# Both expert stages rebuilt: gates multiply between the two layers, one transposed sum, features padded to 128 rows

## The chip, the cores and the metric

One core of a Trainium2 chip runs the whole model in one launch. The metric is device time in microseconds (us), lower is better. The engines are TensorE (PE in the rows, PEld for its weight loads), VectorE (DVE), ScalarE (ACT), GpSimd (POOL) and SyncE (SP, which here only issues transfers). Each has its own instruction queue and waits on semaphores.

## What is computed

The reference is a tower of four layers on 2 x 1024 tokens with 64 features. Each layer adds an attention part and a feed-forward part to `h`. The change concerns the feed-forward parts of layers 2 and 3, both mixtures of experts with two experts chosen per token. `L2` has 4 experts with a hidden width of 128, `L3` has 8 with a hidden width of 64, so both have 512 hidden units in all.

```python
# L2_ffn (its gates come from graph attention scores, softmax over the two best)
out = jnp.zeros_like(x)
for ei in range(NUM_EXPERTS):                      # 4
    g = jnp.where(topk_i == ei, w, 0.0).sum(-1)
    hh = jax.nn.gelu(x @ W1[ei] + b1[ei], approximate=False)
    out = out + g[..., None] * (hh @ W2[ei] + b2[ei])

# L3_ffn (its gates come from a softmax router)
out = tokens
for e in range(E):                                 # 8
    h = jax.nn.gelu(tokens @ w1[e] + b1[e], approximate=False)
    y = h @ w2[e] + b2[e]
    out = out + combine[:, e:e + 1] * y
```

## The kernel before

The program is a list of stages, each a `Stage` with its own tiles and semaphores. A stage ends with a barrier of all engines, so nothing of one stage overlaps the next. The order on each engine is written out by hand. Tokens lie as 16 tiles of 128 (`NT`). `h` is [128 tokens, 16, 64], and `xT` holds the normalised features transposed: 64 feature rows and one row of ones for the bias, by 2048 tokens. `normalise` writes its 64 rows anew ahead of each part.

`run_experts` (L1171) is called twice. For the 4 experts of `graph_ffn` (named moe4, `per_group` 1) it follows `graph_route`. For the 8 experts of `experts_eight` (moe8, `per_group` 2) it follows a router block and is the last stage of work. The trace shows the tiles of both as `moe_...`, so they are told apart by time. What it does:

- SP loads the weights of the stage (L1198 to L1200) once the stage has begun, and PE waits for them (L1204).
- First layer: `hidden(k)` makes, for 512 tokens, four banks of 128 hidden units (L1210). ACT applies Gelu to each bank (L1236). The stationary operand and `xT` have 65 rows.
- Second layer: for every tile of 128 tokens PE makes one product of 64 columns for each expert (L1224), with the hidden units as stationary operand.
- VectorE adds the bias (L1247), multiplies by the gate (L1252), sums over the experts (L1254) and adds to `h` (L1255), tile by tile. For moe8 it also adds `xn` to `h` at the end (L1257).

An f32 product is two instructions in the trace (32 products of the first layer, 64 instructions); a transpose or a bf16 product is one. Other operations that the prediction takes as prices: L825 (a field sum, 128 rows by 512 columns, f32, in bursts), L833 (a transpose from 64 rows back to tokens), L1809 (a product with 64 rows by 512 columns), L690 (a product with a one-hot moving operand), L2585, L2589 and L2561 (the product keys: an f32, a bf16 and an f32 product of 512 columns in turn), L139 and L123 (`normalise`: transposes into PSUM and their copy out), L2532 (bf16 transposes) and L131 (an ACT copy out of PSUM).

## Time and profile before

| | |
|---|---|
| time, median of 3 runs | 4292.23 us (4290.97 to 4296.44) |
| the profiled execution, its own time | 4288.88 us |
| its span, first to last instruction | 4286.8 us |
| mean granted clock of TensorE | 0.797 of 2.4 GHz |
| PE busy over the span | 3475.2 us (81%) |
| DVE / ACT / POOL busy | 3121.5 / 1704.0 / 1701.2 us |

The page cuts the span into 40 slices of 107 us and gives the busy share of every engine and the granted clock in tenths (9 stands for 90% or more). The two expert stages lie in the last three slices. Busy shares over the whole span say little about them, since the stages are separated by barriers: each has to be read from its own stretch. A busy PE is not at its peak, because the instructions are pipelined and their shown durations overlap; what counts is the distance from one start to the next.

### The profile page before, as it was taken

To read this page: it belongs to the slowest core of one execution; us is meant where nothing else is said; L and a number is where in the kernel's file an instruction comes from. 1 tells how busy PE (TensorE), PEld (TensorE's weight loads), DVE (VectorE), ACT (ScalarE), POOL (GpSimd) and SP (SyncE) were. 2 spreads that over 40 slices of the span, in tenths; PEclk is the share of its full clock that TensorE was granted. 3 is DMA by queue.
4 is the path that set the end of the run, shared out by engine and by line. 5 is a ranking of instruction groups with operands and counts; after the bars stand their busy time and mean duration, and the time that the engine had idled before them with its cause. 6 is when DMAs were issued, how large, how long until landed. Compare 5 with 4: busy or idle time off the path is not lost. (4 is left out here: it accounts for less than half of the span.)

```text
span 4286.8 us, 46127 instructions
## 1 busy us (share of the span) xinstructions
PE 3475.2 (81%) x13870; PEld 2074.9 (48%) x13871; DVE 3121.5 (73%) x7474; ACT 1704.0 (40%) x3290; POOL 1701.2 (40%) x1361
## 2 busy tenths in 40 slices
PE   4455799748899998999999999967278888888776
PEld 2223444433444444554444445545167767766664
DVE  4995888658999993329999633269788778887265
ACT  3873533203454553435454534210033433443311
POOL 0000377513767774726777752000043333443100
PEclk7785799859999998999999989967555555555555
DMA  0002000011222221102222210000000000000000
GB/s 25 0 0 61 20 0 0 7 48 41 66 71 69 78 73 39 49 20 64 75 76 74 82 45 20 0 27 0 15 1 0 0 0 0 0 0 0 4 8 10
DMA packets 68781, 125.46 MB, mean 29 GB/s; under 512 B 31156, under 2 KB 32886, under 8 KB 66936
## 3 DMA queue, kind: packets, MB, share of 16 engines
q0 software_dynamic: 32768, 67.17, 5.6%
q1 hardware_dynamic: 35832, 56.18, 4.6%
q8 instruction: 76, 1.25, 0.1%
q14 instruction: 105, 0.86, 0.1%
HBM read 122.75 MB, written 0.52 MB: 29 GB/s over the span
## 5 line engine op out<-in xcount | busy, mean ns | idle before, releaser
L2500 POOL DMA_INDIRECT pkm_got<-in_pk_rows,pkm_rows x1024 | 1075.7, 1050 | 623.1 <-issue 306.7
L2028 POOL TENSOR_TENSOR gat_e<-gat_e,gat_cnt 128x2048 f32<-128x2048 f32 x64 | 351.5, 5493 | 1047.2 <-DVE gat_e L2052 1047.2
L2794 ACT ACTIVATE pkm_e_now<-pkm_ps_l 128x512 f32<-128x512 f32 x512 | 305.4, 597 | 604.7 <-PE pkm_ps_l L2585 549.1
L2585 PE MATMUL pkm_ps_l<-pkm_simT,pkm_pick 128*128 128x512 f32 x1024 | 541.0, 610 | 1.2 <-DVE pkm_y_now L3146 0.7
L1975 PE MATMUL gat_ps_a<-graph_feat,gat_turned 128*128 128x5 f32 x2048 | 431.0, 339 | 133.2 <-ACT gat_turned L2012 133.2
L2561 PE MATMUL pkm_ps_kv<-pkm_w_now,pkm_table 128*128 128x512 f32 x1024 | 526.0, 595 | 2.1 <-DVE pkm_w_now L3124 2.1
L1975 PEld LDWEIGHTS gat_ps_a<-graph_feat,gat_turned 128*128 128x128 f32 x2048 | 431.5, 315 | 161.1 <-ACT gat_turned L2012 160.3
L3124 DVE SCALAR_TENSOR_TENSOR pkm_w_now<-pkm_ps_m,pkm_e_now 128x512 f32<-128x512 f32 x512 | 348.9, 681 | 108.5 <-PE pkm_ps_kv L2561 96.1
L3137 DVE TENSOR_REDUCE pkm_mx<-pkm_ps_m 128x1 f32<-128x128 f32 (+7 forms) x128 | 97.0, 758 | 354.1 <-PE pkm_ps_m L2627 354.1
L1070 PE MATMUL treeo_ps<-tree_w,treeo_x_now 128*128 128x512 bf16 x1536 | 333.9, 381 | 4.5 <-ACT treeo_x_now L1079 4.5
L2775 ACT ACTIVATE pkm_got<-pkm_got,pkm_weight 128x128 f32<-128x128 f32 x1024 | 324.9, 392 | 1.7 <-DMA pkm_got<-in_pk_rows,pkm_rows 1.5
L2012 ACT COPY gat_turned<-gat_ps_t 128x512 f32<-128x512 f32 x256 | 147.4, 582 | 435.5 <-PE gat_ps_t L1961 435.5
L1129 DVE COPY_PREDICATED treeo_chosen<-tree_path,treeo_ps 128x512 f32<-128x512 uint16 x416 | 278.8, 733 | 35.7 <-PE treeo_ps L1070 35.7
L2561 PEld LDWEIGHTS pkm_ps_kv<-pkm_w_now,pkm_table 128*128 128x128 f32 x1024 | 195.6, 191 | 170.4 <-issue 137.2
L2585 PEld LDWEIGHTS pkm_ps_l<-pkm_simT,pkm_pick 128*128 128x128 f32 x1024 | 180.2, 192 | 168.3 <-issue 144.3
L1961 PE MATMUL gat_ps_t<-ident,gat_e 128*128 128x128 f32 x1024 | 238.8, 394 | 9.0 <-POOL gat_e L2028 9.0
L1070 PEld LDWEIGHTS treeo_ps<-tree_w,treeo_x_now 128*128 128x128 bf16 x1536 | 150.7, 98 | 187.3 <-DVEq L1105 4.7
L825 PE MATMUL field_ps<-field_bell,field_amp 128*128 128x512 f32 x256 | 125.6, 654 | 140.6 <-DVE field_amp L773 140.6
L2589 PE MATMUL pkm_ps_m<-pkm_rankT,pkm_pick_sign 128*128 128x512 bf16 x512 | 195.8, 382 | 19.3 <-DVE pkm_w_now L3124 18.7
L2121 DVE CUSTOM_DVE_ANT_0 gat_seen<-graph_a_src,gat_work 128x2048 f32<-128x2048 f32 x64 | 209.5, 3274 | 1.5
L1961 PEld LDWEIGHTS gat_ps_t<-ident,gat_e 128*128 128x128 f32 x1024 | 203.1, 231 | 9.1 <-POOL gat_e L2028 9.1
L1996 ACT ACTIVATE gat_e<-gat_seen,gat_bias 128x2048 f32<-128x2048 f32 x64 | 128.3, 2004 | 152.9 <-DVE gat_bias L2128 152.9
(666 smaller groups left out, 6151.6 us busy)
## 6 DMA issues: line engine op xcount, KB each, us to landing
pkm_table<-in_pk_table SPq DMA_DIRECT2D x128, 256.0 KB, 2.7
pkm_got<-in_pk_rows,pkm_rows POOLq DMA_INDIRECT x1024
gate_raw<-in_tree_w SPq DMA_DIRECT2D x16, 512.0 KB, 7.8
pkm_pick<-in_pk_pick SPq DMA_DIRECT2D x1, 2048.0 KB
conv_ids<-in_ids SPq DMA_DIRECT2D x2, 512.0 KB, 5.9
emb_pos<-in_positions SPq DMA_DIRECT2D x1, 1024.0 KB
keys_src<-in_edges SPq DMA_DIRECT2D x1, 1024.0 KB
keys_dst<-in_edges SPq DMA_DIRECT2D x1, 1024.0 KB
```

The costliest lines, as they stand in the source:

```text
L1070: mm = pe.matmul(ps[n % BANKS][:, :], x_now[:, par, k // 2, :], w_parts[:, k, c * WIDE:(c + 1) * WIDE], start=(k == 0), stop=(k == 2))
L1129: v.copy_predicated(chosen[:, par, level(c), :, :], spread(path), bank).then_inc(weighed, 1)
L1961: mm = pe.transpose(ps_t[q % 2][:, j, :], e1[:, hd, c:c + P], ident[:, :])
L1975: mm = pe.matmul(ps_as[r][:, hd * 8:hd * 8 + GE + 1], turned[:, q % 2, j, :], feat[:, u, hd, :], start=(u == 0), stop=(u == NT - 1))
L2028: g.tensor_tensor(e1[:, hd, :], e2[:, hd % 2, :], cnt[:, r, :], ALU.mult).then_inc(weighted, 1)
L2121: after(v.tensor_tensor_reduce(out=seen[:, hd, :], in0=a_src[:, hd, :], in1=hide[:, :], scale=1.0, scalar=NEG, op0=ALU.add, op1=ALU.max, a ...
L2500: g.indirect_dma_start(got[:, q % GOT_RING, k, :], None, d["pk_rows"], bass.IndirectOffsetOnAxis(ap=rows[:, r, i, k:k + 1].bitcast(U32), a ...
L2561: pe.matmul(ps_kv[:, seg % 2, :], table[:, n // PIECE % RING, n % PIECE, :], w_now[:, n % 2, :], start=(c == 0), stop=(c == CHUNKS - 1)).t ...
L2585: pe.matmul(ps_l[:, n % 2, :], pick[:, c, :], simT[:, u % 2, hh, :], start=True, stop=True).then_inc(l_made, 1)
L2775: op = a.activation(got[:, slot, k, :], got[:, slot, k, :], ACT.Copy, scale=weight[:, g % 2, 2 * t + hh, k:k + 1])
L2794: a.activation(e_now[:, n % 2, :], ps_l[:, n % 2, :], ACT.Exp).then_inc(exp_done, 1)
L3124: v.scalar_tensor_tensor(w_now[:, n % 2, :], ps_m[:, n % 2, :], RANK_BASE, e_now[:, n % 2, :], ALU.is_gt, ALU.mult).then_inc(w_done, 1)
```

## The change

- Each group of 128 hidden units is multiplied, between the layers, by the gates of its experts. For that the gates are transposed: once as bf16 in three parts that add up to the f32 value (`parts`, `gT`), once as f32 (`gT32`). A bf16 product with a constant 0/1 matrix `spread` copies the gates to the 128 rows of a group's hidden units (`gate`), and VectorE multiplies Gelu's result by it (`scaled_hid`).
- The second layer then has its weights as stationary operand, and all four groups and the bias (`b2` times `gT32`) add up in one bank `ps_o`, features by 512 tokens. ACT copies it out (`keep_output`), four transposes turn it back to tokens (`turn_back`), and VectorE adds it to `h` (`add_back`).
- `xT` has 128 rows, with rows 65 to 127 zero; `w1` is padded in the same way. One memset at the program's begin is new.
- The stage's weights and `spread` are loaded in the stage ahead, during the routing; the routing's last engine waits for them.

PE, the expert stage of moe4 (names begin with `moe4_`: `ps_h` first layer, `ps_y` second layer), before:

```order
L1210 MATMUL moe4_ps_h3<-xT,moe4_w1 128x512
L1224 MATMUL moe4_ps_y0_0<-moe4_w2,moe4_hid 128x64 x4
L1224 MATMUL moe4_ps_y1_0<-moe4_w2,moe4_hid 128x64 x4
L1224 MATMUL moe4_ps_y0_0<-moe4_w2,moe4_hid 128x64 x4
L1224 MATMUL moe4_ps_y1_0<-moe4_w2,moe4_hid 128x64 x4
L1210 MATMUL moe4_ps_h0<-xT,moe4_w1 128x512
```

The first layer of 512 tokens came as one block and the second as 16 short products (32 in moe8). The same engine now, in the head of the stage (`ps_t` and `ps_o` take the transposed gates, `ps_g` the spread ones):

```order
L1228 MATMUL moe4_ps_h0<-xT,moe4w_w1 128x512
L1228 MATMUL moe4_ps_h1<-xT,moe4w_w1 128x512
L1228 MATMUL moe4_ps_h2<-xT,moe4w_w1 128x512
L1265 MATMUL moe4_ps_t<-moe4_ident_bf,moe4_parts 12x128 x16
L1272 MATMUL moe4_ps_o<-ident,graph_gates 4x128 x16
L1236 MATMUL moe4_ps_g0<-moe4_gT,moe4_spread_bf 128x512
L1236 MATMUL moe4_ps_g1<-moe4_gT,moe4_spread_bf 128x512
L1236 MATMUL moe4_ps_g0<-moe4_gT,moe4_spread_bf 128x512
L1245 MATMUL moe4_ps_o<-moe4_gT32,moe4w_b2 128x512
L1247 MATMUL moe4_ps_o<-moe4_scaled_hid,moe4w_w2 128x512
```

Three first-layer products, 32 transposes of gates and three spreads stand ahead of the first output. Then PE goes round in a step of hidden, gate, output, with a bias product every fourth step and a turn back from n = 8 on:

```order
L1228 MATMUL moe4_ps_h0<-xT,moe4w_w1 128x512
L1236 MATMUL moe4_ps_g0<-moe4_gT,moe4_spread_bf 128x512
L1245 MATMUL moe4_ps_o<-moe4_gT32,moe4w_b2 128x512
L1247 MATMUL moe4_ps_o<-moe4_scaled_hid,moe4w_w2 128x512
L1228 MATMUL moe4_ps_h1<-xT,moe4w_w1 128x512
L1236 MATMUL moe4_ps_g1<-moe4_gT,moe4_spread_bf 128x512
L1247 MATMUL moe4_ps_o<-moe4_scaled_hid,moe4w_w2 128x512
L1228 MATMUL moe4_ps_h2<-xT,moe4w_w1 128x512
L1236 MATMUL moe4_ps_g0<-moe4_gT,moe4_spread_bf 128x512
L1247 MATMUL moe4_ps_o<-moe4_scaled_hid,moe4w_w2 128x512
L1255 MATMUL moe4_ps_t<-ident,moe4_oT 128x64 x4
```

The short products are gone, and every product of the loop has 512 columns. The diff, cut to its core:

```diff
+def load_experts(sp, d, name, w, loaded):
+    sp.dma_start(w["w1"][:, :, :], d[f"{name}_w1"]).then_inc(loaded, 16)
+    sp.dma_start(w["w2"][:, :, :], d[f"{name}_w2"]).then_inc(loaded, 16)
+    sp.dma_start(w["b2"][:, :], d[f"{name}_b2"]).then_inc(loaded, 16)
+    sp.dma_start(w["spread"][:, :, :], d[f"{name}_spread"]).then_inc(loaded, 16)
...
+        @block.gpsimd
+        def _(g):
+            g.memset(gT[:, :], 0.0).then_inc(gT_cleared, 1)
+            g.tensor_copy(ident_bf[:, :], ident[:, :])
+            g.tensor_copy(spread[:, :, :], w["spread"][:, :, :]).then_inc(idents_ready, 1)
...
+            def hidden(n):
+                if n >= 3:
+                    pe.wait_ge(hid_kept, n - 2)
+                k, g = n // GROUPS, n % GROUPS
+                pe.matmul(ps_h[n % 3][:, :], w1[:, g, :], xT[:, k * 512:k * 512 + 512],
+                          start=True, stop=True).then_inc(hid_made, 1)
+            def gate(n):
+                k, g = n // GROUPS, n % GROUPS
+                pe.wait_ge(gT_kept, k // 2 + 1)
+                if n >= 2:
+                    pe.wait_ge(scaled, n - 1)
+                pe.matmul(ps_g[n % 2][:, :], spread[:, g, :], gT[:, k * 512:k * 512 + 512],
+                          start=True, stop=True).then_inc(g_made, 1)
+            def output(n):
+                k, g = n // GROUPS, n % GROUPS
+                if g == 0:
+                    if k > 0:
+                        pe.wait_ge(o_kept, k)
+                    pe.wait_ge(plain_kept, k + 1)
+                    pe.matmul(ps_o[:, :], b2[:, :], gT32[:, k * 512:k * 512 + 512], start=True, stop=False)
+                pe.wait_ge(scaled, n + 1)
+                mm = pe.matmul(ps_o[:, :], w2[:, g, :], scaled_hid[:, n % 3, :], start=False, stop=(g == GROUPS - 1))
+                mm.then_inc(used, 1)
+            def turn_back(k):
+                pe.wait_ge(o_kept, k + 1)
+                if k >= 2:
+                    pe.wait_ge(added, k - 1)
+                for j in range(4):
+                    mm = pe.transpose(ps_t[:, k % 2, j * D:j * D + D], oT[:, k % 2, j * P:j * P + P], ident[0:D, 0:D])
+                mm.then_inc(back, 1)
             hidden(0)
+            hidden(1)
+            hidden(2)
+            pe.wait_ge(idents_ready, 1)
+            pe.wait_ge(parts_ready, 1)
+            for half in range(2):
+                for t in range(half * TB, half * TB + TB):
+                    mm = pe.transpose(turned[0:3 * E, t * P:t * P + P], parts[:, t, :, :].rearrange("p k e -> p (k e)"),
+                                      ident_bf[:, :])
+                mm.then_inc(turned_ready, 1)
             for k in range(4):
+                if k >= 1:
+                    pe.wait_ge(plain_kept, k)
                 for j in range(4):
+                    mm = pe.transpose(ps_o[0:E, j * P:j * P + P], gates[:, 4 * k + j, :], ident[:, :])
+                mm.then_inc(plain_made, 1)
+            pe.wait_ge(plain_kept, 4)
+            for n in range(N + 2):
+                if 3 <= n < N:
+                    hidden(n)
+                if n < N:
+                    gate(n)
+                if n >= 2:
+                    output(n - 2)
+                if n >= 8 and n % 4 == 0:
+                    if n == 8:
+                        pe.wait_ge(gT_kept, 2)
+                    turn_back((n - 8) // 4)
+            turn_back(N // GROUPS - 1)
...
+            for k in range(4):
+                v.wait_ge(plain_made, k + 1)
+                v.tensor_copy(gT32[:, k * 512:k * 512 + 512], ps_o[0:E, :]).then_inc(plain_kept, 1)
...
+            for n in range(N):
+                v.wait_ge(hid_kept, n + 1)
+                v.wait_ge(g_made, n + 1)
+                if n >= 3:
+                    v.wait_ge(used, n - 2)
+                v.tensor_tensor(scaled_hid[:, n % 3, :], hid[:, n % 4, :], ps_g[n % 2][:, :], ALU.mult).then_inc(scaled, 1)
...
+            load_experts(sp, d, "moe4", experts, experts_loaded)
+            sp.wait_ge(experts_loaded, EXPERT_LOADS)
...
-             "ident": sb("ident", [P, P]), "eps": sb("eps", [P, 1]), "inv_wT": sb("inv_wT", [D, D])}
...
+                v.memset(m["xT"][D:P, :], 0.0).then_inc(loaded, 1)
+                v.wait_ge(loaded, 17)
                 v.memset(m["xT"][D:D + 1, :], 1.0)
```

## Rows read from the trace of the kernel before

**Rows 1.** The page: granted TensorE clock in 40 slices of the span, tenths

```profile
PEclk7785799859999998999999989967555555555555
```

**Rows 2.** Windows, moe4 and moe8: length, busy us (x) per engine, PEclk, DMA share, GB/s

```profile
4048.25:4109.72 61.47, 54.88 (x160) 38.16 (x160) 26.60 (x64) 10.84 (x17) 0.00 (x0) 0.50 0.02 7
...
4207.73:4281.43 73.70, 58.01 (x288) 38.31 (x288) 44.30 (x81) 10.84 (x17) 0.00 (x0) 0.50 0.03 8
```

**Rows 3.** Timeline, moe4: start, us, engine, line, operands, [idle before <- what ended it]

```profile
4047.33 0.22 DVE L2222 TENSOR_TENSOR graph_gates<-graph_gates,route_mean 128x64 f32<-128x64 f32 x1
...
4052.32 14.02 PE L1210 MATMUL moe_ps_h<-xT,moe_w 65*128 65x512 f32 x16 [21.14 <-DMA moe_b<-in_moe_b]
...
4054.43 0.60 ACT L1236 ACTIVATE moe_hid<-moe_ps_h 128x512 f32<-128x512 f32 x1 [4.89 <-PE moe_ps_h L1210]
...
4109.49 0.23 DVE L1255 TENSOR_TENSOR h<-h,moe_total 128x64 f32<-128x64 f32 x1
```

**Rows 4.** Timeline, the last instruction of moe8

```profile
4280.21 1.22 DVE L1257 TENSOR_TENSOR h<-h,xn 128x1024 f32<-128x1024 f32 x1
```

**Rows 5.** Windows for the clock: L1210, L1809, an L825 burst, the idle behind it, L690

```profile
4053.00:4065.00 12.00, 12.00 (x15) 4.72 (x14) 0.00 (x0) 3.91 (x7) 0.00 (x0) 0.50 0.00 0
2888.00:2912.00 24.00, 24.00 (x30) 9.37 (x29) 23.80 (x14) 8.19 (x14) 0.00 (x0) 0.50 0.00 1
118.68:134.94 16.26, 16.26 (x32) 6.86 (x32) 16.12 (x11) 9.90 (x4) 0.00 (x0) 0.86 0.00 1
135.00:140.00 5.00, 0.00 (x0) 0.00 (x0) 4.93 (x5) 5.00 (x5) 0.00 (x0) 1.00 0.00 0
...
24.00:31.00 7.00, 7.00 (x33) 3.16 (x32) 0.00 (x0) 2.06 (x3) 0.00 (x0) 1.00 0.01 2
```

**Rows 6.** Timeline, PE: the last two L825 bursts and the L833 transposes

```profile
273.22 15.80 PE L825 MATMUL field_ps<-field_bell,field_amp 128*128 128x512 f32 x32 [15.02 <-DVE field_amp L773]
304.12 29.43 PE L825 MATMUL field_ps<-field_bell,field_amp 128*128 128x512 f32 x64 [15.11 <-DVE field_amp L773]
333.49 1.68 PE L833 MATMUL field_turned<-ident,field_fieldT 64*128 64x64 f32 x16
```

**Rows 7.** Windows, L2589 alone (PE, PEld): the bf16 products of 100 us

```profile
2400.00:2500.00 100.00, 19.33 (x51) 4.99 (x51) 1.00 0.28 81
```

**Rows 8.** Groups, POOL: line, operands, xcount | busy us, mean ns | idle before

```profile
L1153 POOL MEMSET treeo_chosen<- 128x2048 f32 x16 | 28.9, 1804 | 1.0
...
L2491 POOL CAST pkm_iota<-pkm_e_now 128x1024 bf16<-128x1024 f32 x1 | 1.0, 1036 | 0.1
```

**Rows 9.** Timeline, PE: sixteen bf16 transposes at half clock

```profile
948.04 1.90 PE L2532 MATMUL pkm_ps_x<-pkm_ident_bf,pkm_shared 128*128 128x128 bf16 x16 [15.92 <-DVE pkm_shared L3021]
```

**Rows 10.** Timeline, the transposes of L139 and the copy behind the first four

```profile
4117.53 3.25 PE L139 MATMUL lnwav_banks<-ident,xn 128*64 128x128 f32 x16 [10.34 <-DVE xn L119]
4118.63 0.68 DVE L123 COPY xT<-lnwav_banks 64x512 f32<-64x512 f32 x1 [0.56 <-PE lnwav_banks L139]
```

**Rows 11.** Groups, operations of 512 columns that read PSUM on DVE and ACT

```profile
L1618 DVE TENSOR_TENSOR wav_y<-wav_y,wav_ps 128x512 f32<-128x512 f32 x2 | 1.4, 688 | 7.0 <-PE wav_ps L1486 7.0
...
L131 ACT COPY xT<-lnwav_banks 64x512 f32<-64x512 f32 x2 | 1.2, 578 | 3.8 <-PE lnwav_banks L139 3.8
```

**Rows 12.** Windows, the clock right behind the transposes of rows 10

```profile
4120.80:4123.60 2.80, 1.07 (x7) 0.97 (x8) 0.54 (x3) 0.58 (x1) 0.48 (x9) 1.00 0.01 3
```

**Rows 13.** Groups, DVE: an addition of 256 columns out of PSUM

```profile
L1247 DVE TENSOR_TENSOR moe_y<-moe_ps_y,moe_b 128x256 f32<-128x256 f32 x16 | 6.8, 424 | 33.9 <-PE moe_ps_y L1224 33.5
```

**Rows 14.** Timeline, the program's begin

```profile
1.23 1.76 DVE L3227 MEMSET xT<- 1x2048 f32 x1 [1.09 <-PEq L3326]
```

**Rows 15.** Timeline, the routing ahead of moe4

```profile
4036.15 0.22 DVE L2197 TENSOR_SCALAR route_rden<-graph_agg 128x64 f32<-128x64 f32 x1 [3.72 <-DMA route_order<-in_order]
```

**Rows 16.** Windows, product keys' attention: 128-row products with 64-row and short ones among

```profile
2560.00:2748.00 188.00, 176.43 (x701) 97.04 (x699) 57.90 (x102) 69.41 (x168) 31.25 (x32) 1.00 0.04 12
2748.00:2756.00 8.00, 7.33 (x21) 3.52 (x20) 0.29 (x1) 3.12 (x6) 0.00 (x0) 0.79 0.00 0
```

More of the change, by code:

```diff
@@ L1229, in _, with keep_hidden @@
         @block.scalar
         def _(a):
[L1231 to L1236 removed]
+            def keep_hidden(n):
+                a.wait_ge(hid_made, n + 1)
+                if n >= 4:
+                    a.wait_ge(scaled, n - 3)
+                a.activation(hid[:, n % 4, :], ps_h[n % 3][:, :], ACT.Gelu).then_inc(hid_kept, 1)
@@ new lines, in keep_output @@
+            def keep_output(k):
+                a.wait_ge(used, GROUPS * (k + 1))
+                if k >= 2:
+                    a.wait_ge(back, k - 1)
+                a.copy(oT[:, k % 2, :], ps_o[0:D, :]).then_inc(o_kept, 1)
+            for n in range(3):
+                keep_hidden(n)
+            a.wait_ge(gT_cleared, 1)
+            for half in range(2):
+                a.wait_ge(turned_ready, half + 1)
+                a.copy(gT[0:3 * E, half * S:half * S + S], turned[0:3 * E, half * S:half * S + S]).then_inc(gT_kept, 1)
@@ new lines, in _, with expert_tables @@
+            for n in range(N):
[4 more added lines that the diff above has]
+                v.tensor_tensor(scaled_hid[:, n % 3, :], hid[:, n % 4, :], ps_g[n % 2][:, :], ALU.mult).then_inc(scaled, 1)
+                if n >= 11 and n % 4 == 3:
+                    add_back((n - 11) // 4)
+            for k in (2, 3):
+                add_back(k)
+def expert_tables(per_group):
+    E = GROUPS * per_group
+    spread = np.zeros((P, GROUPS, P), np.float32)
+    for part in range(3):
+        for g in range(GROUPS):
+            for n in range(P):
+                spread[part * E + g * per_group + n * per_group // P, g, n] = 1.0
+    return spread
@@ L1260, in experts_eight, with expert_layouts @@
+def expert_layouts(w1, b1, w2, b2):
+    wide = np.zeros((P, GROUPS, P), np.float32)
+    wide[0:D], wide[D] = w1, b1
+    out = np.zeros((P, GROUPS, P), np.float32)
+    out[:, :, 0:D] = w2
+    bias = np.zeros((b2.shape[0], P), np.float32)
+    bias[:, 0:D] = b2
+    return wide, out, bias
 def experts_eight(nc, m, d):
@@ L1675, in graph_ffn @@
         graph_attention(nc, m, own, d)
-        graph_route(nc, own, d)
-        run_experts(nc, m, d, "moe4", 1, own["gates"], False)
+        with Stage(nc, "moe4w") as outer:
+            experts = expert_weights(outer, 1)
+            graph_route(nc, own, d, experts)
+            run_experts(nc, m, d, "moe4", 1, own["gates"], False, experts)
 def edge_keys(nc, m, own, d):
```

137 lines of the change are left out of this document (60 added, 77 removed).

## The prediction

> **What bounds the kernel now.** I read the page's clock row first: over the last twelve slices TensorE is granted half its clock, 1.2 of 2.4 GHz [rows 1]. Both expert stages lie there. Then the windows of the two stages, since barriers make each a sum of its own: moe4 takes 61.5 us and moe8 73.7 us, each from the moment its engines may start to its last VectorE instruction [rows 2 to 4]. In both, PE is the busiest engine (54.9 of 61.5 us, 58.0 of 73.7 us) and the clock is 0.50 throughout. The timeline of moe4 gives the shape [rows 3]: the gates are done at 4047.55, the stage starts at 4048.25, PE starts at 4052.32 because it waits for the weights (4.1 us), and the end is DVE's last addition at 4109.72. moe8 starts at 4207.73 and ends at 4281.43 [rows 2, 4]. So what the change can touch is 135 us of 4287, and what counts is how long PE needs and at which clock.
>
> Why is the clock low while PE has no idle time? The windows say it [rows 5]. L1210, 65 rows by 512 columns, runs 12 us without a break at 0.50. L1809, 64 rows by 512 columns, runs 24 us without a break at 0.50. L825, the same instruction with 128 rows, begins at 0.50 too, but its 16.26 us have a mean of 0.86: the clock rose to 1.00 on the way. Continuous work of half the rows does not lift it, and with all the rows it does. The change pads the first layer to 128 rows, and its new products have 128 rows as well, the bias and the turn back apart.
>
> The Trainium skill, "TensorE: Matmul & The Clock Gate", Part 1, says that "the default state is throttled, and activity releases the throttle"; it counts how busy PE has been and says nothing of rows. By that rule L1210 and L1809 would have come to full speed, and this trace disagrees (0.50 over 24 us). By the page the padding would also add nothing to the clock; that is the third case below, whose time is worked out there from rows.
>
> **The prices at either clock.** An f32 product is two instructions of 512 columns. At 1.00 one takes 0.426 us, from two bursts that differ by 32 instructions: (29.43 - 15.80) / 32 [rows 6]. At 0.50 sixteen take 14.02 us, 0.88 each with the last one's way out [rows 3]; I take 0.86. The bf16 product of 512 columns: in 100 us of product keys there are 51 to 52 rounds of f32 pair, bf16, f32 pair, so a round is 1.92 us [rows 7]; less 4 x 0.426 that leaves 0.22 us, 0.43 at half clock. That round is the very mix of the new step, and it also shows that changing between f32 and bf16 adds nothing. What a rise of the clock costs: the burst of 16.26 us has (1 - 0.86) x 2 x 16.26 = 4.6 us at half clock, in which half the time is lost, 2.3 us [rows 5].
>
> **The new stage, on PE, from its start.** The list is the same in both stages.
> - Three first-layer products, 6 x 0.86 = 5.2 us, with no wait for weights. They hide POOL's memset and two casts (1.8 and at most 1.04 us [rows 8], and a short one, together about 3 us), DVE's five small operations on gates and, in moe8, the addition of `xn`. If that cover were gone, PE would wait for POOL by its excess.
> - 16 bf16 transposes: 1.9 us [rows 9].
> - 16 f32 transposes in four rounds. Bank `ps_o` is single, so each waits for DVE's copy. Four transposes and the way to DVE take 1.10 us (4117.53 to 4118.63), the copy 0.68, the way back some 0.07: 1.85 x 4 = 7.4 us [rows 10].
> - Gates 0 to 2. `gate(2)` waits for the first multiplication: 0.43, then 0.39 to the next engine (first layer's start 4052.32, two instructions, Gelu at 4054.43 [rows 3]), 0.69 on DVE [rows 11], 0.06 back, 0.43: 2.0 us.
> - That is 16.5 us at half clock. The 7.1 us of dense full-row work at its beginning are longer than the 4.6 us after which the burst's clock was up, and L139's transposes too were followed by a clock of 1.00 [rows 12]. After a burst the clock stayed at 1.00 through 5 us of idle [rows 5]. So I take off 1.2 us, for half of the bf16 transposes and one round, and keep 0 to 3 for the range: 15.3 us.
> - The loop has 13 hidden, 16 outputs and 4 bias products, 33 f32 products or 66 instructions: 66 x 0.426 = 28.1 us. 13 gates more: 2.8 us. Its start is at half clock again, since the rounds of transposes leave PE idle for half of their time: the first bias costs 0.86 us more (it has 4 or 8 rows, so I do not let it count for the rise), then the rise as in a burst, 2.3 us. Together 3.2 us, within 2 to 4.5.
> - 16 transposes back: 16 in 1.68 us, the same form, at full clock [rows 6]: 1.7 us.
> - The tail behind the last output: 0.39 to ACT, its copy 0.58 [rows 11], 0.07 to PE, transposes counted, 0.25 to DVE (as in 1.10 above, less four transposes), its addition 0.42 [rows 13]: 1.7 us.
> - Inside the loop nothing else ends late at full clock: a step is 1.92 us, DVE's multiplication 0.69, Gelu 0.60 [rows 3], both needed a step or two later. The bank `ps_o` is the closest: the bias of the next 512 tokens waits for ACT's copy, 0.39 + 0.58 + 0.07 = 1.04 us, while hidden and gate of that step fill 0.85 + 0.22 = 1.07. I add 0.5 us for such ends.
>
> Sum: 15.3 + 28.1 + 2.8 + 3.2 + 1.7 + 1.7 + 0.5 = 53.3 us. Against 61.5 in moe4 that is -8.2 us, against 73.7 in moe8 -20.4 us. The second layer of moe8 had 256 short instructions where the new one has no more than moe4, which is why the same list gains more there.
>
> The Trainium skill, same page, Part 4, says that transposes do not bring the clock up, because they do not count as busy in the same way. The trace disagrees: right behind L139's 16 transposes the clock is 1.00 [rows 10, 12]. By the page the 1.2 us that I took off would be lost, 2.4 us over both stages.
>
> **Beside the stages.** At the begin, DVE first clears 64 x 2048 of `xT` and then writes the row of ones; a memset of that length takes 1.76 us [rows 14], and the first was on the path already: +1.8 us. The loads move into the routing. Before, three transfers of together 0.40 MB by their shapes took 4.1 us from the stage's start to that of PE; the four new ones, 0.79 MB, take at most twice that, 8.2 us. They are issued behind the routing's own, by 4036.15 at the latest [rows 15], and would have landed by 4044.4, with the routing ending at 4047.55 [rows 3]: hidden by 3 us; if that cover is gone, moe4 starts later by the excess. SP has nothing queued behind that wait but the barrier. They could slow the routing's own transfer, for which DVE waits 3.7 us [rows 15]: 0 to 2 us, and I take 0, as it is issued first. In moe8 they have 20 us. All other stages keep their instructions.
>
> Total: -8.2 - 20.4 + 1.8 = -26.8 us. The profiled span of 4286.8 would be 4260.0. That execution took 4288.88 in all, 2.1 us more than its span and 3.3 less than the median of 4292.23, and carried over to the median the forecast is 4292.2 - 26.8 = 4265.4 us.
>
> **The ways it could go.**
> 1. As summed, 4265 us, 4259 to 4272 with the bounds: 72%.
> 2. The clock rises but falls back. The bias (every fourth step) and the turn back (two steps later) stream few rows. For it: in the product keys, two 64-row products with an idle of 0.7 us between brought the mean to 0.79 over 8 us [rows 16]. Against it: 188 us of a like mix with 64-row and short products in it ran at 1.00 [rows 16]. Three falls a stage cost one rise each: 6 x 1.7 to 2.3 = 10 to 14 us, 4275 to 4280 us. With the preamble's rise missing too, up to 4284: 12%.
> 3. The clock never rises, because half of what the first layer streams is padding with zeros, or because the short transposes break it up. Then each stage is 16.5 + 66 x 0.86 + 13 x 0.43 + 16 x 0.21 + 1.7 + 0.5 = 84.4 us, +22.9 in moe4 and +10.7 in moe8: with the begin 4327.6 us, slower. This is the case on the other side: the new list has more columns to stream than the old one and lives by the clock. Between the two ends lie 62 us, so the sign turns when 43% of the stream's gain from the clock is missing. Against it: L690's moving operand is one-hot, nearly all zeros, and holds 1.00 [rows 5]. 6%.
> 4. The clock is up from the first products on and through the transposes, so that the loop starts at 1.00: 4 us less in each stage, 4257 us: 6%.
> 5. The preamble or the barrier costs more than the rows show (POOL late, loads slow), 2 to 5 us a stage: 4270 to 4276 us: 4%.
>
> **How the numbers follow.** The forecast is the first case, 4265.4 us. The range goes from 4256 (most of case 4) to 4280 (the better part of cases 2 and 5), with some 16 to 18% left out. About 0.2%, 8.6 us, is what a measurement of this kernel can tell from no change. Faster by more (below 4283.6): cases 1, 4, 5 and nearly all of 2, 92%. Within: 3%. Slower: 5%.
>
> **What would show it.** In the windows of the two stages: lengths near 53 us each and alike, and mean clocks near 0.8 instead of 0.50. In the timeline: PE starting with the stage, three products, then a stretch of rounds with DVE copies some 7 us long, then a loop whose steps are 1.92 us apart. DVE and ACT idle for most of the loop, waiting for PE. If steps stay at 3.9 us, the clock's term is wrong; if they are between with the clock at 1.00, a wait that I priced at nothing is there (bank `ps_o` first). The begin 1.8 us later in its first load shows the memset.

## The result and the profile after

The changed kernel takes 4266.8 us (median of four runs, 4256.6 to 4268.0), the kernel before, run on the same chip, 4292.7 us. The ratio is 0.9933, with a 95% interval of 0.9921 to 0.9946. The forecast was 4265.4 us, in a range of 4256 to 4280, and faster.

The profiled execution is the fastest of the four, 4256.57 us with a span of 4254.7, some 10 us below the others. Most of that 10 us is not the change's, as the table below shows.

The page's clock row of the kernel after, to be held against [rows 1]. The last two slices hold moe4 and moe8 and went from 5 to 7; no other slice differs by more than one:

```profile
PEclk7776799859999998999999999967665555555577
```

Windows of the kernel after, columns as in [rows 2]: moe4, then moe8.

```profile
4044.67:4094.99 50.32, 45.34 (x136) 18.55 (x136) 18.09 (x29) 15.06 (x23) 2.59 (x3) 0.93 0.00 0
4199.03:4249.01 49.98, 44.92 (x136) 18.41 (x136) 19.44 (x30) 15.06 (x23) 2.68 (x3) 0.94 0.00 0
```

The two stages went from 61.47 to 50.32 us and from 73.70 to 49.98 us, at a mean clock of 0.93 and 0.94 where it was 0.50. The instruction count of PE fell from 160 to 136 and from 288 to 136. Both stages are alike now, as they have the same list of products.

Around them, windows of the product keys, of the wavelet stage between the two expert stages, and of the routing ahead of moe8; first before, then after:

```profile
896.26:2803.87 1907.61, 1749.30 (x6174) 860.56 (x6174) 1333.83 (x5281) 846.39 (x2073) 1094.99 (x1034) 0.96 0.19 54
4122.07:4180.86 58.79, 40.58 (x218) 36.65 (x218) 35.35 (x65) 8.26 (x17) 0.48 (x9) 0.60 0.00 1
4193.87:4206.81 12.94, 5.64 (x32) 5.58 (x32) 6.08 (x22) 1.59 (x2) 0.00 (x0) 0.56 0.00 1
```

```profile
900.15:2799.40 1899.25, 1741.23 (x6174) 856.87 (x6174) 1334.22 (x5281) 847.15 (x2073) 1097.32 (x1034) 0.96 0.20 54
4107.50:4171.23 63.73, 45.11 (x218) 39.63 (x218) 35.36 (x65) 8.28 (x17) 0.48 (x9) 0.54 0.00 1
4183.84:4198.10 14.26, 6.96 (x32) 6.90 (x32) 6.08 (x22) 1.59 (x2) 0.00 (x0) 0.50 0.00 0
```

The starts and ends of these windows give the whole difference, stretch by stretch, after less before:

| stretch | forecast | measured |
|---|---|---|
| up to the start of the product keys (896.26 to 900.15) | +1.8 | +3.9 |
| product keys | 0 | -8.4 |
| from there to the start of moe4 | 0 | +0.9 |
| moe4 | -8.2 | -11.1 |
| from its end to the start of moe8 | 0 | +6.0 |
| moe8 | -20.4 | -23.7 |
| sum | -26.8 | -32.4 |

Both kernels run the same instructions in the product keys. In the runs shown below, the stage takes 1903.5 us in a second execution of the changed kernel and 1904 to 1908 in all the others. So I count those 8 us as this one execution's. Without them the sum is -24.0, and the difference of the medians is -25.9. In the second execution, against the same one of the kernel before, the rows of the table are +3.4, -4.1, -1.1, -8.1, +7.3 and -23.7, together -26.3: moe4 is as forecast there, and the product keys give half as much.

Timeline of moe4 after, its head, PE, DVE and POOL:

```profile
4044.67 1.80 POOL L1218 MEMSET moe_gT<- 128x2048 bf16 x1 [35.06 <-SPq L45]
...
4044.71 4.45 PE L1228 MATMUL moe_ps_h<-xT,moe4w_w 128*128 128x512 f32 x6 [17.53 <-PEq L48]
4044.71 1.81 DVE L1317 CAST moe_parts<-graph_gates 128x64 bf16<-128x64 f32 x1 [0.73 <-PEq L48]
...
4047.61 0.20 DVE L1321 CAST moe_parts<-moe_left 128x64 bf16<-128x64 f32 x1
...
4049.08 1.06 PE L1265 MATMUL moe_ps_t<-moe_ident_bf,moe_parts 128*12 128x128 bf16 x16
...
4050.07 0.60 PE L1272 MATMUL moe_ps_o<-ident,graph_gates 128*4 128x128 f32 x4
4050.71 0.68 DVE L1326 COPY moe_gT<-moe_ps_o 4x512 f32<-4x512 f32 x1 [2.91 <-PE moe_ps_o L1272]
...
4051.44 0.60 PE L1272 MATMUL moe_ps_o<-ident,graph_gates 128*4 128x128 f32 x4 [0.77 <-DVE moe_gT L1326]
...
4057.20 1.12 PE L1245 MATMUL moe_ps_o<-moe_gT,moe4w_b 4*128 4x512 f32 x2
...
4058.25 2.08 PE L1247 MATMUL moe_ps_o<-moe_scaled_hid,moe4w_w 128*128 128x512 f32 x2
```

PE starts with the stage. No load is waited for, and DVE's and POOL's preparation ends before the first products do. Sixteen bf16 transposes take 1.06 us, and a round of f32 transposes with its copy 1.37 us: the clock was up before them and stayed up. The loop (the first bias) starts 12.5 us into the stage. Then the clock goes down once, as L1247 with 2.08 us shows, for 3.4 us in all.

In moe8 the head is slower: the six instructions of the first three products stay at half clock (5.4 us, where moe4 needs 4.4), and the clock rises within the bf16 transposes, 6.0 us into the stage where it was 3.3 us in moe4.

Windows for the clock of the kernel after: the rounds, the dip behind them, the rest of the moe4 loop, and moe8 from its bf16 transposes to its end:

```profile
4050.10:4056.80 6.70, 2.97 (x19) 1.11 (x18) 3.45 (x6) 1.60 (x2) 0.00 (x0) 1.00 0.00 0
4058.40:4061.50 3.10, 3.10 (x4) 1.17 (x5) 0.00 (x0) 0.00 (x0) 0.00 (x0) 0.50 0.00 0
4062.50:4094.00 31.50, 30.90 (x84) 12.30 (x82) 10.02 (x16) 9.51 (x17) 0.00 (x0) 1.00 0.00 0
4204.50:4248.50 44.00, 39.44 (x131) 16.53 (x130) 14.71 (x23) 12.58 (x20) 0.00 (x0) 0.99 0.00 1
```

In the loop PE is busy for 30.9 of 31.5 us at 1.00, and no dip comes in moe8 once the clock is up.

### The profile page after: what moved, and what is told of

It is laid out like the page before. It is cut to its first block and busy times, and to the rows that moved or that the text cites. A ratio compares the mean times of both kernels' runs of the same rounds, so it can differ in the third digit from the quotient of the medians.

```text
span 4254.7 us, 45764 instructions
## 1 busy us (share of the span) xinstructions
PE 3450.0 (81%) x13694; PEld 2036.1 (48%) x13695; DVE 3089.8 (73%) x7389; ACT 1714.0 (40%) x3302; POOL 1708.8 (40%) x1367
## 5 line engine op out<-in xcount | busy, mean ns | idle before, releaser
L825 PE MATMUL field_ps<-field_bell,field_amp 128*128 128x512 f32 x256 | 124.6, 650 | 141.4 <-DVE field_amp L773 141.4
```

## The experiments

My theory after the result: the padding is what brings the clock up. The new scheme and the early loads shorten the list and take a wait away. Rivals: the scheme alone brings the clock up, or the loads are hidden anyway. A second question was what sets the pace of the new stage, and a third where its clock is lost. Diffs are against the changed kernel unless said.

**The changed kernel once more.**

> The changed kernel once more, for its spread. If the 32 us between the profiled executions are the change's alone, the two expert stages last 50 us each again (clock near 0.9 over them), product keys last 1899 us and the wavelet stage 63.7 us as in the first trace. If a part of it is luck of one execution, the expert stages are the same again within 2 us and the product keys or the wavelet stage differ by several us.

4265.2 us against 4293.4 before, ratio 0.9936 (0.9919 to 0.9953). moe8 takes 49.97 us again; moe4 takes 53.37, for its clock stays down longer, from 11.0 to 21.3 us into the stage. The first two windows lie in the last round and in the pause behind it, the others in the dip and in the rest of the loop:

```profile
4056.50:4057.50 1.00, 0.56 (x4) 0.21 (x4) 0.41 (x1) 0.00 (x0) 0.00 (x0) 1.00 0.00 0
4057.60:4058.20 0.60, 0.00 (x0) 0.13 (x2) 0.17 (x1) 0.00 (x0) 0.00 (x0) 0.50 0.00 0
...
4059.00:4067.00 8.00, 7.62 (x10) 2.85 (x11) 2.18 (x4) 0.60 (x1) 0.00 (x0) 0.50 0.00 0
4068.00:4099.00 31.00, 30.19 (x82) 12.11 (x81) 9.34 (x15) 9.48 (x16) 0.00 (x0) 1.00 0.00 1
```

The same program, two executions, 3 us apart in one stage: the dip lasts 3.4 us in one and 10.3 in the other, so its length is a matter of the execution. Here the clock fell while PE was waiting, ahead of the loop. The wavelet stage takes 65.0 us here.

**The new scheme without the padding.**

```diff
-                pe.matmul(ps_h[n % 3][:, :], w1[:, g, :], xT[:, k * 512:k * 512 + 512],
+                pe.matmul(ps_h[n % 3][:, :], w1[0:D + 1, g, :], xT[0:D + 1, k * 512:k * 512 + 512],
```

> The first layer uses 65 of the 128 rows (weights and features), the rest is the changed kernel. Theory clock-by-rows: the three products ahead of the transposes no longer lift the clock and two of the five long instructions of a step count half, so the clock rises late or not at all: both stages at least 58 us, up to 84 us if it stays at 0.50; total +16 to +68 us. Rival (the new order gains by itself, rows don't matter): both stages 50 us at a clock near 0.9, total unchanged.

4271.6 us, ratio 0.9947 (0.9930 to 0.9963), some 5 to 6 us above the changed kernel, where I had expected 16 or more. Both stages at a clock of 0.78 and 0.79:

```profile
4047.74:4104.29 56.55, 51.22 (x134) 20.54 (x136) 18.10 (x29) 15.06 (x23) 2.60 (x3) 0.78 0.00 1
4209.63:4265.51 55.88, 50.47 (x134) 20.31 (x136) 19.43 (x30) 15.06 (x23) 2.68 (x3) 0.79 0.00 0
```

The clock does not rise in the head of the stage, where a round takes 1.79 us instead of 1.37. But it rises in the loop, whose gate and output products have 128 rows, 24.5 and 23.0 us into the stage, and does not fall again. So the padding of the first layer is worth 3 to 6 us a stage here. It is not the whole of the clock's rise: the new scheme also brings it up by itself, only later.

**The old scheme with the padding alone**, against the kernel before: `xT` and `w1` on 128 rows with one memset of ones over rows 64 to 127 (the weights below the bias row are zeros), the other users of `xT` cut back to 65 rows.

```diff
-        w1 = s.sb("w1", [D + 1, GROUPS, P])
+        w1 = s.sb("w1", [P, GROUPS, P])
...
-                v.memset(m["xT"][D:D + 1, :], 1.0)
+                v.memset(m["xT"][D:P, :], 1.0)
```

> The kernel before with nothing but the first layer padded to 128 rows (one memset of ones over 64 rows, zero weights). Theory clock-by-rows: the clock rises some 5 us into the first block of 16 instructions and saves about 4.7 us there, and a part of the later blocks; then VectorE (1.8 us a tile in moe4, 2.8 in moe8) sets the pace: moe4 50 to 57 us, moe8 62 to 69 us, total -8 to -20 us. Rival (rows don't matter): stages 61.5 and 73.7 us at 0.50, total unchanged.

4264.9 us, ratio 0.9936 (0.9919 to 0.9952): as fast as the whole change. It gains 28 us, 8 more than the most that I had expected. Its windows, with the wait for the loads inside:

```profile
4045.28:4091.78 46.50, 35.68 (x160) 25.80 (x160) 26.67 (x64) 10.84 (x17) 0.00 (x0) 0.76 0.04 12
4194.43:4257.34 62.91, 42.20 (x288) 28.08 (x288) 44.34 (x81) 10.84 (x17) 0.00 (x0) 0.69 0.04 11
```

Against [rows 2], the same number of instructions (160 and 288), the first layer's with 63 rows more that add nothing to the result, take 15.0 and 10.8 us less. The four cells, in us for moe4 / moe8, show what each part does. The changed kernel stands with both its executions:

| first layer | 65 rows | 128 rows |
|---|---|---|
| old scheme | 61.5 / 73.7 | 46.5 / 62.9 |
| new scheme, loads early | 56.6 / 55.9 | 50.3 and 53.4 / 50.0 |

With 8 experts the new scheme with its loads takes 13 us off the padded old one. With 4 experts it costs 4 to 7 us: padding alone gains more in moe4 than the whole change. The two parts overlap, as both bring the clock up: on 65 rows the new scheme with its loads takes 4.9 and 17.8 us off the old one. A run further down splits the loads off.

**One memset of ones instead of two.**

```diff
-                v.memset(m["xT"][D:P, :], 0.0).then_inc(loaded, 1)
-                v.wait_ge(loaded, 17)
-                v.memset(m["xT"][D:D + 1, :], 1.0)
+                v.memset(m["xT"][D:P, :], 1.0)
```

> The changed kernel with one memset of ones over rows 64 to 127 of the features at the begin (the padded weights are zero, so the product is the same). If the begin's 3.1 us are the second memset and its wait, the first work on VectorE comes about 2.2 us earlier than in the changed kernel and nothing else moves; total -2 us, less than the spread of runs. If they are something else (the longer memset itself), it stays.

4263.5 us, ratio 0.9925 (0.9909 to 0.9942). The first of these is the begin of the changed kernel, the second that of this one:

```profile
1.23 1.76 DVE L3344 MEMSET xT<- 64x2048 f32 x1 [1.10 <-PEq L3444]
3.48 1.76 DVE L3346 MEMSET xT<- 1x2048 f32 x1 [0.48 <-DVE xT L3344]
5.29 0.06 DVE L3347 MEMSET eps<- 128x1 f32 x1
```

```profile
1.23 1.76 DVE L3344 MEMSET xT<- 64x2048 f32 x1 [1.10 <-PEq L3442]
3.04 0.06 DVE L3345 MEMSET eps<- 128x1 f32 x1
```

A memset of 64 rows costs what one of a single row costs, 1.76 us. The wait between the two adds 0.48. The begin ends 2.2 us earlier, and the zeros in the weights make the ones harmless. The total moved by 1.7 to 3.2 us, within the intervals. In this execution the clock dipped in both expert stages (53.4 and 52.8 us), for 10.3 and 6.8 us.

**The loads inside the stage**, as before the change.

```diff
+        @block.sync
+        def _(sp):
+            load_experts(sp, d, name, w, loaded)
...
+            pe.wait_ge(loaded, EXPERT_LOADS)
```

> The changed kernel, but the four weight tables of each expert stage are loaded at the start of that stage, as before the change, not in the routing stage ahead. Theory (the loads were hidden by being moved, which took their wait off the start of each stage): each expert stage is longer by the wait that the stages of the kernel before showed ahead of their first product (3 to 5 us from the DMA issue to the landing, more for the wider tables), less what POOL's memset of 1.8 us and DVE's preparation already cover: +3 to +6 us per stage, and 1 to 2 us are given back in the two routing stages, whose DMA waits shorten. Total +5 to +10 us, 4270 to 4276. Rival (the preparation on DVE and POOL covers the loads, since only the first-layer products need them first): under +2 us per stage, total within 3 us of the changed kernel.

4273.0 us against 4292.1, ratio 0.9954 (0.9937 to 0.9970). PE starts 4.6 us into moe4, at the last table's landing:

```profile
4052.09 4.20 PE L1235 MATMUL moe_ps_h<-xT,moe4w_w 128*128 128x512 f32 x5 [20.62 <-DMA moe4w_spread<-in_moe_spread]
```

The stages take 57.5 and 58.3 us, so the early loads are worth 4 to 8 us a stage, and 6 to 8 us in all. The dips blur it: both stages have one of 10.3 us here. Held against the execution of the changed kernel with a moe4 dip of the same length, the loads are worth 4.1 us in moe4 (57.5 against 53.4).

**The gate transposes in four banks** (on top of the one memset), so that no round waits for DVE's copy of the last.

```diff
+        plain = [ps_g[0], ps_g[1], ps_o, ps_h[0]]
...
-                if k >= 1:
-                    pe.wait_ge(plain_kept, k)
-                    mm = pe.transpose(ps_o[0:E, j * P:j * P + P], gates[:, 4 * k + j, :], ident[:, :])
+                if k == 3:
+                    pe.wait_ge(hid_kept, 1)
+                    mm = pe.transpose(plain[k][0:E, j * P:j * P + P], gates[:, 4 * k + j, :], ident[:, :])
...
+                if n < 4:
+                    pe.wait_ge(plain_kept, n + 1)
```

> The kernel with one memset of ones, with the four rounds of gate transposes in four banks (the two gate banks, the output bank and one hidden bank) in place of one, so that a round does not wait for DVE's copy of the round before. Theory (the four rounds of 1.37 us are a chain of PE, DVE, PE): the preparation shortens by 1.5 to 3 us in each stage, the moe8 stage measures about 48 us where the clock stays at 1.00; the total is 3 to 5 us below the kernel with one memset, 4259 to 4261. Rival (the rounds are hidden behind something else that ends at the same time, or the shorter preparation makes the clock fall back, as it did in moe4): no gain in the total, and a moe4 stage of 50 to 54 us as before.

4252.9 us, ratio 0.9908 (0.9892 to 0.9925). That is 10.6 us below the kernel that it is built on by the medians, which were taken on two chips, and 7 us by the ratios, whose intervals overlap; I had expected 3 to 5. The rounds are dense now, here in moe8:

```profile
4202.82 1.04 PE L1273 MATMUL moe_ps_g<-ident,route_gates 128*8 128x128 f32 x8
4203.69 0.60 PE L1273 MATMUL moe_ps_o<-ident,route_gates 128*8 128x128 f32 x4
4204.13 0.60 PE L1273 MATMUL moe_ps_h<-ident,route_gates 128*8 128x128 f32 x4
4204.86 0.39 PE L1237 MATMUL moe_ps_g<-moe_gT,moe_spread_bf 128*128 128x512 bf16 x1
4206.74 0.38 PE L1237 MATMUL moe_ps_g<-moe_gT,moe_spread_bf 128*128 128x512 bf16 x1 [1.49 <-DVE moe_scaled_hid L1341]
```

The stages take 47.8 and 48.7 us, 5.6 and 4.1 less than in the kernel with one memset. From the first gate transpose to the first bias the stages take 4.2 us instead of 7.6 and 7.4 (7.1 and 7.2 in the changed kernel, where no dip begins before the bias), so 3 us a stage are the rounds' own time. The rest is a shorter dip, 3.4 us in both. It still dips once in either stage, with no pause between the rounds. Against the moe8 of the changed kernel, which had no dip, the gain is 1.3 us.

**The gate product twice**: a second time into the same bank, with the same values.

```diff
-                pe.matmul(ps_g[n % 2][:, :], spread[:, g, :], gT[:, k * 512:k * 512 + 512],
-                          start=True, stop=True).then_inc(g_made, 1)
+                for twice in range(2):
+                    mm = pe.matmul(ps_g[n % 2][:, :], spread[:, g, :], gT[:, k * 512:k * 512 + 512],
+                                   start=True, stop=True)
+                mm.then_inc(g_made, 1)
```

> The changed kernel with the gate product of each of the 16 steps issued twice into the same bank (the second gives the same values, so the result is the same). Theory (the steps, 1.92 us apart at a clock of 1.00, are as long as the products in them, two of f32 with two passes of 0.426 us and one of bf16 with one of 0.22, so PE sets the pace): each step is 0.22 us longer, +3.5 us per stage, +7 us in all, 4272 to 4275. Rival (the pace is set by the chain of hidden product, activation, multiplication and output product, with PE waiting inside it): 0 to +1 us per stage, total within 2 us of the changed kernel.

4270.2 us, ratio 0.9947 (0.9931 to 0.9964). moe8, with no dip in either kernel, takes 53.2 us instead of 50.0. Its steps:

```profile
4224.85 1.02 PE L1228 MATMUL moe_ps_h<-xT,route_w 128*128 128x512 f32 x2
...
4227.00 1.02 PE L1228 MATMUL moe_ps_h<-xT,route_w 128*128 128x512 f32 x2
```

2.15 us apart, against 1.93 in the changed kernel: each step pays the 0.22 us in full. moe4, with a dip of 3.4 us in this kernel as in the first execution of the changed one, takes 53.4 instead of 50.3. PE sets the pace. The total is 3 to 5 us above the changed kernel, less than the 7 that I had expected.

**The multiplication twice**: once more on DVE, ahead of the real one, into a buffer that nobody reads.

```diff
+        spare = s.sb("spare", [P, N, 512])
...
+                v.tensor_tensor(spare[:, n, :], hid[:, n % 4, :], ps_g[n % 2][:, :], ALU.mult)
```

> The changed kernel with one more DVE multiplication per step (the same operands, into a buffer nobody reads, ahead of the real one), so DVE has about 0.6 us more in each of the 16 steps. Theory (PE sets the pace, as the doubled gate product showed with +3.3 us in moe8): the first step of the loop is up to 0.6 us later, the rest is covered, each stage +0 to +1.5 us, total within 3 us of the changed kernel, 4263 to 4270. Rival (the multiplication lies on a chain that PE only just covers, since hidden, gate and output products wait for each other's banks): +0.3 to +0.6 us a step, 5 to 10 us per stage, 4275 to 4285.

4266.7 us (4258.5 to 4278.7), ratio 0.9945 (0.9923 to 0.9966), as the changed kernel. But moe8 takes 54.3 us, 4.4 more, and at first sight that speaks for the rival. The windows and DVE's timeline show the steps:

```profile
4216.00:4224.00 8.00, 7.25 (x9) 2.60 (x10) 3.28 (x7) 0.60 (x1) 0.00 (x0) 0.50 0.00 0
4226.00:4256.00 30.00, 29.53 (x80) 11.74 (x79) 16.50 (x27) 9.33 (x16) 0.00 (x0) 1.00 0.00 1
```

```profile
4226.64 0.69 DVE L1340 TENSOR_TENSOR moe_spare<-moe_hid,moe_ps_g 128x512 f32<-128x512 f32 x1 [1.65 <-ACT moe_hid L1295]
...
4228.58 0.69 DVE L1340 TENSOR_TENSOR moe_spare<-moe_hid,moe_ps_g 128x512 f32<-128x512 f32 x1 [0.65 <-ACT moe_hid L1295]
```

In the loop the steps are still 1.94 us apart, PE is busy for 29.5 of 30 us and DVE still idles. What is longer is a dip at the loop's start, 10.3 us at half clock, which costs 4 us. DVE's work is hidden. The clock fell at 4214.7, as the first gate product began and so before any added multiplication had run. Whether the multiplication lengthened the dip, as it delays the first outputs, can't be told for certain, but moe4 has a dip of the same length in the second execution of the changed kernel, which has no such multiplication.

**A version put together from this**: moe4 in the old scheme, padded, with its tables loaded in the routing; moe8 in the new scheme with four banks; one memset of ones.

```diff
-            experts = expert_weights(outer, 1)
+            experts = row_weights(outer, 1)
             graph_route(nc, own, d, experts)
-            run_experts(nc, m, d, "moe4", 1, own["gates"], False, experts)
+            row_experts(nc, m, "moe4", 1, own["gates"], False, experts)
```

> A version put together from what the runs showed: moe4 with the old scheme (second layer per token block, gates applied on DVE, 4 experts) on 128 padded rows and with its tables loaded in the routing stage; moe8 with the changed scheme and the gate transposes in four banks; one memset of ones at the start. Theory (padding is what lifts the clock in both schemes; with 4 experts the old scheme then has less work, 46.5 us with its loads inside; with 8 experts the new one has less, 50.0 against 62.9 us): moe4 stage 42 to 45 us, moe8 48 to 50 us, total 4252 to 4258, below both kernels and below padding alone. Rival (what moe4 saves is given back by the wavelet stage behind it, which was 3 to 6 us longer in each run with a shorter moe4, or the clock falls back sooner when the loads are early): moe4 47 us or more or a wavelet stage over 65 us, total 4260 to 4265.

4248.3 us, ratio 0.9901 (0.9884 to 0.9917):

```profile
4048.53:4090.32 41.79, 36.30 (x160) 25.56 (x160) 26.69 (x64) 10.84 (x17) 0.00 (x0) 0.79 0.00 1
4190.32:4238.90 48.58, 45.65 (x134) 19.13 (x136) 19.10 (x30) 15.05 (x23) 2.68 (x3) 0.91 0.00 0
```

> The version put together before, once more and in more rounds: 4246 to 4251, ratio to the kernel before 0.989 to 0.991; moe4 41 to 45 us, moe8 48 to 50 us. If its first runs were a favourable chip or execution: 4252 to 4256.

The same kernel again: 4245.4 us against 4293.1, ratio 0.9900 (0.9883 to 0.9916); the stages take 41.9 and 49.0 us. That beats both kernels, the changed one by some 20 us by the medians and 14 to 15 by the ratios, or 0.3 to 0.5% of the whole.

**Padding and early loads in both stages, old scheme** (as above, with `row_experts` for moe8 as well).

> Both expert stages in the old scheme on 128 padded rows, with their tables loaded in the routing stages and one memset of ones: the two simple parts of the change without its new scheme. Theory (padding and early loads add up; the new scheme is worth its place with 8 experts alone): moe4 42 us as in the version put together before, moe8 58 to 61 us (62.9 with the loads inside), total 4256 to 4261. Rival (the new scheme's early loads are what shortens moe8, or the clock rises as far as in the new scheme): moe8 under 55 us, total 4248 to 4253.

4255.9 us, ratio 0.9914 (0.9897 to 0.9930), stages of 41.8 and 59.1 us. So these two small edits without any new scheme come out 8 to 11 us below the changed kernel, though the intervals of the ratios still touch. This is also the fair comparison for the new scheme, with the loads early and the rows padded on both sides (the memsets differ, but they lie outside the stages): it costs 8 to 12 us in moe4 (50.3 and 53.4 against 41.8) and saves 9 in moe8 (50.0 against 59.1), so taken together it brings nothing. With four banks it saves 10 in moe8 and costs 6 in moe4.

**A product in each pause of the rounds** (on top of the one memset).

```diff
                 mm.then_inc(plain_made, 1)
+                pe.matmul(ps_g[k % 2][:, :], w1[:, 0, :], xT[:, 0:512], start=True, stop=True)
```

> The kernel with one memset of ones, and behind each of the four rounds of gate transposes one more f32 product of 512 columns (the first one of the first layer again, into a gate bank that the loop overwrites), while PE would wait for DVE's copy: 0.85 us of work in a pause that the rounds, 1.37 us apart, leave to about that much. Theory (the thin work of the rounds, four to eight rows out and pauses between them, is what the clock falls back on behind them: a stretch at 0.50 follows in the moe4 stages of 50 to 54 us and in none of the moe8 stages of 50.0 us): no stretch at 0.50 behind the rounds in either stage, the rounds at 1.4 to 1.6 us, moe4 49.5 to 51 us and moe8 50 to 51 us, total 4258 to 4262. Rival (the fall has nothing to do with the rounds but with when the stage begins): a fall in the clock in moe4 in spite of the added products, moe4 53 to 56 us, moe8 50 to 55 us, total 4263 to 4268.

4256.2 us, ratio 0.9920 (0.9906 to 0.9934). By the medians, from two chips, that is 7.3 us less than the kernel it is built on; the ratios, 0.9920 and 0.9925, do not tell the two apart. The stages take 50.6 and 48.5 us, against 53.4 and 52.8. Windows of this kernel, moe8 from the rounds on, and the dip in moe4; then the dip in moe8 of the kernel with one memset:

```profile
4204.50:4248.00 43.50, 41.81 (x135) 17.32 (x136) 14.84 (x24) 12.56 (x20) 0.00 (x0) 1.00 0.00 1
4060.50:4066.00 5.50, 4.77 (x8) 1.51 (x8) 1.97 (x3) 0.00 (x0) 0.00 (x0) 0.74 0.00 0
```

```profile
4217.50:4223.00 5.50, 5.50 (x7) 1.82 (x7) 0.70 (x2) 0.00 (x0) 0.00 (x0) 0.50 0.00 0
```

The rounds take hardly longer (in moe8 5.8 us from the first gate transpose to the first gate product, 5.6 in the changed kernel), since the added products fill PE's pauses: the theory gets that. moe8 has no dip and moe4 one of 3.4 us, which the expectation had excluded. But the changed kernel, without fillers, has just that in its first execution, and moe8 is 1.4 us shorter here than there because the clock rose 3.0 us earlier in its head, ahead of the fillers. Over all profiled executions, the stages of the new scheme on 128 rows with rounds in one bank and no fillers (12 of them) have dips of 3.4 us twice, 6.8 once, 10.3 six times and none three times; with four banks (4 stages) 3.4 us three times and 6.9 once; with fillers (2 stages) 3.4 us and none. That the thin stretch makes the dip longer fits these numbers, but they are few. It is not shown, and a dip comes with dense rounds too.

## Why the prediction was right, step by step

- **Clock by rows.** Right. The padded old scheme settles it: the same instructions, 0.76 and 0.69 instead of 0.50. The forecast's claim that half the rows do not lift the clock also holds with the first layer on 65 rows, where the clock rose only in the loop. The Trainium skill, "TensorE: Matmul & The Clock Gate", Part 1, which goes by how busy PE is, doesn't tell these two kernels apart; the measurement does.
- **The prices at full clock.** Right: steps 1.93 us apart against 1.92, the four transposes back 0.39 us from their start to that of the next product (4227.86 to 4228.25) against 0.42 [rows 6]. But I had read from the product keys' rounds that changes of the product's kind cost nothing, after taking the bf16 price as what the round leaves over. That reading could not have shown such a cost, and between products of 128 and of 8 rows there is one, below.
- **The head, 15.3 us.** It took 12.5 in moe4 and 13.9 in moe8 (4199.03 to 4212.91, the first bias). I had four rounds at 1.85, partly at half clock, and took only 1.2 us off for the rise. The clock was up for all rounds in both stages, so a round was 1.37 us; at half clock it is 1.79, as the run on 65 rows shows. In moe4 it was up by the bf16 transposes already (16 in 1.06 us, where I took 1.9 [rows 9]), in moe8 it rose within them (1.31). The size was off, by 2.8 and 1.4 us.
- **The rise at the loop's start, 3.2 us.** In moe8 it did not come: the clock stayed up through rounds in which PE worked less than half of the time (in moe4 2.97 of 6.70 us). That the loop starts at full clock was my case 4, which I gave 6%. In moe4 one dip came, of 3.4 us at half clock in one execution and 10.3 in the other. So the stages lie between cases 1 and 4. The Trainium skill, "TensorE: Matmul & The Clock Gate", Part 1, also says that the point at which the clock rises moves from run to run of one kernel, by half a microsecond either way. The executions agree that it moves, but by more: in the two executions of the version put together above it rose 5.7 and 3.0 us into moe8.
- **Ends inside the loop, 0.5 us.** Too small. moe8's loop and tail took 36.1 us, where my terms without the rise make 34.8. The timeline of the changed kernel has it at the bias:

```profile
4220.72 1.02 PE L1228 MATMUL moe_ps_h<-xT,route_w 128*128 128x512 f32 x2
...
4223.90 1.02 PE L1228 MATMUL moe_ps_h<-xT,route_w 128*128 128x512 f32 x2
...
4225.83 1.02 PE L1228 MATMUL moe_ps_h<-xT,route_w 128*128 128x512 f32 x2
```

A step with a bias is 3.18 us where 1.93 and two instructions of 0.426 make 2.78. The 0.4 us come three times. `ps_o`, which I had suspected, is at most a small part: PE shows no pause between the gate at 4221.58 and the bias at 4221.89, 0.1 us later than a product follows a gate elsewhere. The rest lies behind the start of the bias (1.05 us to the output product instead of 0.85, and 0.96 from that to the hidden one). The weight loads of the same stretch show where:

```profile
4221.88 0.29 PEld L1245 LDWEIGHTS moe_ps_o<-moe_gT,route_b 8*128 8x128 f32 x2 [0.64 <-ACT moe_oT L1300]
...
4222.93 0.30 PEld L1247 LDWEIGHTS moe_ps_o<-moe_scaled_hid,route_w 128*128 128x128 f32 x2 [0.76 <-issue]
4223.47 0.19 PEld L1228 LDWEIGHTS moe_ps_h<-xT,route_w 128*128 128x128 f32 x1 [0.24 <-issue]
```

The load for the hidden product begins 0.43 us ahead of it, under the product before. Those for the bias and for the first product behind it begin 0.01 us ahead of theirs, so they are not hidden. That this accounts for the whole 0.4 us is argued, not shown.

- **The begin, +1.8 us.** It was +2.3 to the end of the begin (5.35 against 3.10) and +3.1 to the first work on tokens. The second memset also waits 0.48 us for the first; I had not priced the wait.
- **Loads hidden.** Right: PE starts with the stage, and with the loads put back it starts 4.6 us late. DVE's wait for the routing's own transfer, which I had left at 0 of 0 to 2 us more, was 0.5 us longer (4.25 against 3.72 [rows 15]).
- **All other stages unchanged.** Their instructions are, their times not. The wavelet stage and the routing behind moe4 took 4.9 and 1.3 us more in the profiled execution, with the same instructions at a lower clock (0.54 and 0.50, against 0.60 and 0.56). That gives 6 us back. Whether the change does it is open, as the kernel before has one profiled execution only. Nor had these two stages been at half clock throughout in it, as I had read from the clock row's tenths. Over 14 profiled executions of 12 kernels the wavelet stage took 58.7 to 65.1 us, and it doesn't follow moe4's length: it was 58.7 us with a moe4 of 53.8, 59.0 with one of 41.8, and 65.0 with one of 53.4. The kernel with two multiplications, whose stages are the changed kernel's, had the shortest one. I did not find what decides it.

So the mechanism, the rise of the clock, was right. That the total came within 1.4 us was luck, since errors of 1 to 6 us had both signs: both stages better than said (-6.2 us together, -3.2 in the second execution), the stretch between them worse (+6.0), what lies ahead of the product keys worse (+2.1).

## What to carry to other kernels

Where TensorE runs without a pause and yet at half clock, look at how many rows its products have: padding 65 to 128 with zeros in the weights cost two changed shapes, a wider memset and a slice in three other places, and brought 28 us, as much as the whole change. Whether fewer than 128 rows would do was not measured. Take a large change apart before keeping it: of this one, the padding and the early loads were worth more in moe4 without the new scheme, and the new scheme earned its place with 8 experts alone, where it replaces 256 short instructions instead of 128. Thin preparation in front of a dense loop is worth making dense in several banks for its own time, 3 us a stage here; that it also shortens the dip behind it, or that filler alone helps, is not shown.

## What the hardware showed that I had not expected

- DVE's cast of 64 columns beside POOL's memset took 1.81 us and ended within 0.1 us of it; the same cast by itself takes 0.20 us (both in the timeline of moe4 after). In moe8 it was 1.84. The Trainium skill, "SBUF — State Buffer", "SBUF: two separate sides", says that VectorE, when its instruction runs in a mode with two ports, and GpSimd share a pair of ports under an exclusive lock, and that whichever starts second waits for the whole instruction of the other. The trace agrees: POOL started first, by 0.04 us. That the cast runs in such a mode it does not show. Here it cost nothing, as PE was still in its first products.
- The clock stayed at 1.00 through 6.7 us in which PE worked 2.97 us. In moe4 it then fell 13.6 us into the stage, with PE fully busy in the loop; in the second execution of the same kernel it fell at 11.0 us, in the pause between the last round and the first gate product; and in moe8 it did not fall in either. The same instructions give all three.
- Four f32 products of 512 columns, added to each stage in PE's pauses, made the rounds 0.2 us longer in moe8, where by themselves they take 3.4 us at full clock (8 x 0.426).
